# The last attention's first keys, query and row maxima, placed among the last batches of the dense layer before it

## The edit

The attention gets a reference to the phase before it (`before=ffn2`), and the dense layer one to the attention (`following`). The dense layer's list now also holds steps of the attention: keys and query of batch 0 at places 2.3 to 2.48, the two `half` loads of unit 0 at 2.32 and 2.49, the clearing of two of the three pairs of `kst`/`qst` buffers at 2.26 and 3.03, the load of unit 1 at 3.05, the 32 maxima of unit 0 at 2.67 to 3.75, the table warm-up at 3.55, and the closing and turning of the maxima at 3.75 and 3.85. Every engine of the dense layer hands these steps to the attention's own code. The dense layer's last batch has its normalisation at 0.2 to 1.0, its split and logits at 1.92 to 1.98 and its four `f2_hidden` steps at 2.12 (2.74 before). From the first maximum on, its steps take turns on banks 0 to 3 of PSUM (0 to 7 before), the maxima on the pairs 4/5 and 6/7. The attention's list begins with four value steps (seven before); nine stand in unit 0's cycle (six before), and all 32 maxima of unit 1 stand there too (25 before), as does `fold`. The buffers are laid out in another order, so that those written early lie over ones of the dense layer that have been read by then; waits guard them.

```diff
     def work(self, sc, mine):
...
+        late_qst = c.sbuf(sc, "qst", [P, HALVES, SEQ], F32R)
+        self.probs = slots(6)
+        self.vt = c.sbuf(sc, "vt", [P, len(KEY_CHUNKS), HEADS, VW])
+        if self.softmax:
+            self.accs = c.sbuf(sc, "accs", [P, BANK])
+            self.rden = c.sbuf(sc, "rden", [P, 12, GROUP])[:, 0:4, :]
         self.qp = c.pair(sc, "qp", [P, KC, SEQ])
-        self.vt = c.sbuf(sc, "vt", [P, len(KEY_CHUNKS), HEADS, VW])
+        self.qst = [c.sbuf(sc, "qst", [P, HALVES, SEQ], F32R), late_qst]
         self.kst = [c.sbuf(sc, "kst", [P, HALVES, CTX], F32R) for _ in range(3)]
...
     def cycle_maxima(self, u, i):
...
+        if self.before and u == 0:
+            first = 7 * i if i < 4 else 28 + 4 * (i - 4)
+            return self.max_steps(1)[first:first + 7] if i < 4 else (self.max_steps(1)[28:] if i == 4 else self.max_steps(2)[5 * (i - 5):5 * (i - 5) + (5 if i < 6 else 2)])
...
     def slot_steps(self, u, i):
...
         if g == 0:
-            if i < 6:
+            if self.before and b == 0:
+                steps += self.value_steps(b, 4 + 2 * i, min(6 + 2 * i, LAST_KC + 1))
+            elif i < 6:
                 steps += self.value_steps(b, 7 + i, 8 + i)
...
     def plan(self, mine):
...
+        if self.before:
             put([("ones", f, 2)], -1.1, -1.1)
+            put(self.value_steps(0, 0, 4), -0.3, -0.2, misc)
+        else:
+            (the prelude, as before)
         if self.biased:
-            put([("fold", f)], -0.22, -0.22, between)
+            at = 0.3 if self.before else -0.22
+            put([("fold", f)], at, at, between)
...
+    def steps_ahead(self):
+
+
+        f = self.f
+        first, second = [self.key_steps(0, cc) + self.query_steps(0)[cc:cc + 1] for cc in range(HALVES)]
+        placed = [(2.260, ("ones", f, 0)), (3.03, ("ones", f, 1))] + spread(first, 2.3, 2.310)
+        placed += [(2.320, ("half", f, 0, 0))] + spread(second, 2.47, 2.480) + [(2.490, ("half", f, 0, 1)), (3.05, ("unit", f, 1))]
+        placed += spread(self.max_steps(0), 2.67, 3.75) + [(3.550, ("warm", f))]
+        return placed + [(3.75, ("max_close", f, 0)), (3.85, ("max_turn", f, 0))]
...
 class FeedForward2:
     def work(self, sc, mine):
...
-            ready = self.norm.steps(f, g) if g in mine else []
+            ready, made = self.norm.steps(f, g) if g in mine else [], g == BATCH - 1
             split = [("h_split", f, g), ("logits", f, g)]
-            if g:
+            if made:
+                placed += spread(ready, 0.2, 1.0) + spread(split, 1.92, 1.980)
+                ready = []
+            elif g:
                 ready += split
...
-            placed += spread(hidden, 0, 0.25) if g == 0 else spread(hidden, g - 0.26, g - 0.25)
+            placed += spread(hidden, 0, 0.25) if g == 0 else spread(hidden, 2.12, 2.130) if made else spread(hidden, g - 0.26, g - 0.25)
...
-        self.order = in_order(placed)
-        banked = ("logits", "f2_hidden", "f2_shared", "f2_routed", "n_turn")
+        self.order = in_order(placed + self.following.steps_ahead())
+        banked, late, pairs = ("logits", "f2_hidden", "f2_shared", "f2_routed", "n_turn"), Ring(*range(4)), Ring(4, 6)
         for step in self.order:
-            c.number(step, ring if step[0] in banked else None, 2 if step[0] == "f2_hidden" else 1)
+            if self.following.owns(step):
+                if step[0] == "max":
+                    ring = late
+                self.following.number_ahead(step, ring, pairs)
+            else:
+                c.number(step, ring if step[0] in banked else None, 2 if step[0] == "f2_hidden" else 1)
...
+    def wait_rows_read(self, e):
+        e.wait_ge(*self.rows_read(BATCH - 1))
+        self.wait_hidden(e, BATCH - 1)
+
+    def wait_hidden_read(self, e):
+        k, v = self.c.at(("f2_routed", self.f, TILES - GROUPS - 1, E2 // 2 - 1))
+        e.wait_ge(self.c.filled(k), v)
+
+    def wait_weights_read(self, e):
+        e.wait_ge(self.c.sem("f2_lo"), len(self.parts))
+        k, v = self.c.at(("logits", self.f, BATCH - 1))
+        e.wait_ge(self.c.drained(k), v)
```

More of the change, by code:

```diff
@@ L375, with __init__ @@
 class Attention:
-    def __init__(self, c, norm, f, tag, softmax, biased, after=None, following=None):
+    def __init__(self, c, norm, f, tag, softmax, biased, after=None, following=None, before=None):
         self.c, self.norm, self.f, self.tag, self.softmax, self.biased, self.after = c, norm, f, tag, softmax, biased, after
-        self.following = following
+        self.following, self.before = following, before
+        self.beside, self.seconds, self.last_max, self.split_n = {}, set(), {}, {}
+        self.one_bank = ("keys", "query", "values", "proj", "fold", "turn_acc", "turn_ctx", "max", "max_turn", "n_turn", "scores")
+        self.one_bank += after.BANKED if after else ()
         self.past = (0, 4, 6).index(f)
-        self.wide = 1 if softmax else 2
+        self.wide, self.acc = (1, 3) if softmax else (2, 6)
     def head(self, g, h):
@@ L406, in work, with slots @@
         c, f = self.c, self.f
+        def slots(n):
+            return [c.sbuf(sc, "probs", [P, self.wide, BANK]) for _ in range(n // self.wide)]
+        late_qst = c.sbuf(sc, "qst", [P, HALVES, SEQ], F32R)
[4 more added lines that the diff above has]
+            self.rden = c.sbuf(sc, "rden", [P, 12, GROUP])[:, 0:4, :]
         self.qp = c.pair(sc, "qp", [P, KC, SEQ])
[L408 removed]
+        self.qst = [c.sbuf(sc, "qst", [P, HALVES, SEQ], F32R), late_qst]
         self.kst = [c.sbuf(sc, "kst", [P, HALVES, CTX], F32R) for _ in range(3)]
[L410 to L411 removed]
+        self.probs += slots(PROBS - 6)
+        self.qst.append(c.sbuf(sc, "qst", [P, HALVES, SEQ], F32R))
         if self.softmax:
[L413 removed]
             self.crow, self.cT = c.sbuf(sc, "crow", [P, 4, DM]), c.sbuf(sc, "cT", [P, KC, SEQ])
@@ L509, in put @@
             placed.extend(spread(steps, begin, end))
-        if 0 in mine:
-            put(self.norm.steps(f, 0)[:8], -3.7, -3.6)
-            put(self.norm.steps(f, 0)[9:], -2.45, -2.4, turns)
         for b in mine:
@@ L516, in plan @@
                 put(self.norm.steps(f, b), GROUPS * (b - 1) + 0.05, GROUPS * (b - 1) + 0.9, misc)
[L517 to L531, removed]
@@ L532, in plan @@
-        put([("warm", f)], -0.29, -0.29)
-        if softmax:
-            put([("ones", f, 1)], -1.5, -1.5)
-            put([("ones", f, 2)], -1.1, -1.1)
[L536 to L540, removed]
+        if self.before:
+            put([("ones", f, 2)], -1.1, -1.1)
+            put(self.value_steps(0, 0, 4), -0.3, -0.2, misc)
+        else:
+            if 0 in mine:
+                put(self.norm.steps(f, 0)[:8], -3.7, -3.6)
+                put(self.norm.steps(f, 0)[9:], -2.45, -2.4, turns)
+            put(self.key_steps(0, 0), -3.5, -2.5, prelude)
+            put(self.query_steps(0)[:1], -2.35, -2.3, prelude)
+            put([("half", f, 0, 0)], -2.28, -2.28)
+            put(self.query_steps(0)[1:], -2.25, -2.2, prelude)
+            put(self.key_steps(0, 1), -2, -1.6, prelude)
+            put([("half", f, 0, 1)], -1.25, -1.25)
+            for i, step in enumerate(self.value_steps(0, 0, 7)):
+                if i < 3 or not softmax:
+                    at = -1.5 + 0.5 * (i // 3) + 0.01 * (i % 3)
+                    put([step], at, at, first_values)
+                else:
+                    at = -1.06 + 0.2 * (i - 3)
+                    put([step], at, at, between)
+            put([("warm", f)], -0.29, -0.29)
+            if softmax:
+                put([("ones", f, 1)], -1.5, -1.5)
+                put([("ones", f, 2)], -1.1, -1.1)
+                put(self.max_steps(0) + [("max_close", f, 0)], -1.2, -0.2, first_maxima)
+                put(self.max_steps(1)[:2], -0.2, -0.15, maxima)
+                put([("max_turn", f, 0)], -0.14, -0.14, misc)
+                put(self.max_steps(1)[2:7], -0.13, 0, maxima)
+            put([("unit", f, 1)], -1.1, -1.1)
@@ L568, in plan @@
         self.order = in_order(placed)
-        one_bank = ("keys", "query", "values", "proj", "fold", "turn_acc", "turn_ctx", "max", "max_turn", "n_turn", "scores")
-        one_bank += self.after.BANKED if self.after else ()
-        self.exp_n, self.split_n, self.beside, seconds, last_max, n = {}, {}, {}, set(), {}, 0
+        self.exp_n = {}
         for step in self.order:
[L573 to L593, removed]
@@ new lines, in plan, with number @@
+            self.number(step, ring[step])
+            if step[0] == "scores":
+                self.exp_n[step] = len(self.exp_n)
+    def number(self, step, ring):
+        c, kind = self.c, step[0]
+        c.number(step, ring if kind in self.one_bank else None)
+        if kind == "max" or kind == "scores" and self.wide > 1:
+            second = c.at(step)[0] + 1
+            if second not in self.seconds:
+                self.seconds.add(second)
+                self.beside[step] = second, c.visits[second]
```

(268 more changed lines are left out.)

456 lines of the change are left out of this document (127 added, 329 removed).

## The computation

```python
# layer 2, feed-forward: T = 4 * 512 rows, E = 8 experts, two of them weighted
shared_out = _swiglu(fx @ w_shared_in) @ w_shared_out
probs = jax.nn.softmax(fx @ w_gate + gate_bias, axis=-1)
top_val, top_idx = jax.lax.top_k(probs, 2)
hid = _swiglu(fx @ w1_shared)
for e in range(8):
    routed_out = routed_out + wdense[:, e:e + 1] * (hid @ w2[e])
x = x + shared_out + routed_out

# layer 3, attention: h = layernorm(x), 16 heads of 16, 1601 context rows
q = h @ Wq.T + bq;  k = ctx @ Wk.T + bk;  v = ctx @ Wv.T + bv     # split into heads
scores = einsum('bhqd,bhkd->bhqk', q * SCALE, k)
x = x + softmax(scores, axis=-1) @ v @ Wo.T + bo                  # heads joined
```

## Baseline

| | |
|---|---|
| median of 3 runs | 2703.34 us (2701.74 to 2707.09) |
| the profiled execution | 2698.66 us, its span 2696.8 us |
| TensorE busy in the span | 2542.6 us (94%) |
| VectorE busy | 1635.1 us (61%) |
| ScalarE busy | 1572.6 us (58%) |
| GpSimd busy | 332.6 us (12%) |
| mean granted TensorE clock | 0.966 |

### Its profile

The page is one execution under the profiler, slowest core; times in us unless marked ns, Lnnn a source line. Parts: engine busy times, 40 slices in busy tenths (PEclk is TensorE's granted clock), DMA queues, the critical chain, the costliest instruction groups (busy, mean ns, idle before and its releaser), DMA issues.

```text
span 2696.8 us, 46494 instructions
## 1 busy us (share of the span) xinstructions
PE 2542.6 (94%) x18464; PEld 1260.1 (47%) x18464; DVE 1635.1 (61%) x2983; ACT 1572.6 (58%) x2691; POOL 332.6 (12%) x286
## 2 busy tenths in 40 slices
PE   7999999999898779999899999989989999999987
PEld 3434344343476667776233333258733343434433
DVE  6878888878377664432121221146777888878854
ACT  1777777877501111111678879842238778777773
POOL 2010100100014211111010110012211001010001
PEclk7999999999999889999999999999979999999998
DMA  5433343321300001001845635310052442333400
GB/s 122 74 37 38 62 49 63 48 31 22 103 1 16 1 16 55 1 1 37 125 50 74 73 63 68 66 52 1 1 73 50 50 75 32 43 60 42 47 1 32
DMA packets 68637, 125.13 MB, mean 46 GB/s; under 512 B 20980, under 2 KB 45631, under 8 KB 64967
## 3 DMA queue, kind: packets, MB, share of 16 engines
q1 hardware_dynamic: 67270, 119.73, 29.1%
q10 hardware_dynamic: 1152, 2.44, 0.3%
HBM read 41.59 MB, written 2.10 MB: 16 GB/s over the span
## 4 chain that ended last, share of the span: by engine, by line
PE 54%; DVE 5%; ACT 3%; SPq 2%; issue 2%; ACTq 0%; POOL 0%; DMA 0%; POOLq 0%; DVEq 0%
PE psum L203 24%; PE psum L749 13%; PE psum L214 9%; PE psum L2116 7%; ACT probs L817 2%; DVE mpart L939 2%; SPq L1061 1%; PE psum L2109 1%; PE psum L309 1%; SPq L1062 0%; PE psum L759 0%; DVE stats L336 0%; DMA qst<-qp_lo 0%; ACTq L1062 0%; ACTq L1061 0%
## 5 line engine op out<-in xcount | busy, mean ns | idle before, releaser
L817 ACT ACTIVATE probs<-psum 128x512 f32<-128x512 f32 (+3 forms) x2080 | 1266.0, 690 | 267.8 <-PE psum L203 259.2
L939 DVE TENSOR_REDUCE mpart<-psum 128x2 f32<-128x804 f32 x1024 | 971.8, 991 | 224.8 <-PE psum L203 212.2
L749 PE MATMUL psum<-probs,vt 128*17 128x512 f32 (+1 forms) x4992 | 649.9, 599 | 3.8 <-ACT probs L817 3.1
L203 PE MATMUL psum<-qst,kst 64*128 64x512 f32 (+3 forms) x2496 | 607.7, 440 | 18.1 <-ACT probs L817 7.8
L203 PE MATMUL psum<-kst,qst 62*128 62x402 f32 x2048 | 473.0, 413 | 26.6 <-DVE mpart L939 23.8
L203 PEld LDWEIGHTS psum<-qst,kst 64*128 64x128 f32 (+3 forms) x2496 | 284.5, 182 | 382.9 <-issue 196.9
L203 PEld LDWEIGHTS psum<-kst,qst 62*128 62x128 f32 x2048 | 228.7, 192 | 302.8 <-DVE mpart L939 188.3
L749 PEld LDWEIGHTS psum<-probs,vt 128*17 128x17 f32 (+1 forms) x4992 | 92.3, 96 | 211.8 <-issue 176.0
L214 PE MATMUL psum<-wv,ctxT 128*32 128x256 f32 (+1 forms) x2448 | 170.1, 397 | 0.8 <-DVE kp_lo L920 0.8
L214 PE MATMUL psum<-ctxT,wk 128*32 128x512 f32 (+1 forms) x1536 | 147.9, 510 | 10.7 <-DMA ctxT<-in_ctxT 8.1
L2161 ACT ACTIVATE inner<-psum 128x512 f32<-128x512 f32 x32 | 19.1, 597 | 211.7 <-PE psum L2116 211.7
(11 more groups left out here) (340 smaller groups left out, 2637.2 us busy)
## 6 DMA issues: line engine op xcount, KB each, us to landing
kst<-kp_hi SPq DMA_DIRECT2D x144, 200.1 KB, 5.9
ctxT<-in_ctxT SPq DMA_DIRECT2D x36, 512.0 KB, 5.4
kst<-kp_lo SPq DMA_DIRECT2D x72, 200.1 KB, 5.4
qst<-qp_hi SPq DMA_DIRECT2D x144, 64.0 KB, 4.6
kst<-kp_hi SPq DMA_DIRECT2D x84, 100.1 KB, 2.9
qst<-qp_lo SPq DMA_DIRECT2D x72, 64.0 KB, 5.1
kst<-kp_lo SPq DMA_DIRECT2D x42, 100.1 KB, 3.0
stage<-in_L_ffn_W SPq DMA_DIRECT2D x16, 256.0 KB, 3.9
```

Of the source, the lines that this page charges most:

```text
L203: last = e.matmul(dst, lhsT, rhs, start=i == 0, stop=i == len(pairs) - 1)
L749: t = e.matmul(c.bank(self.acc)[32 * h:32 * h + VW, :], self.vt[0:kn, kc, self.head(g, h), :], p[0:kn, h % self.wide, :], start=kc == 0, s ...
L817: e.activation(self.probs[n % slots][0:kn, :, :], c.psum[0:kn, k:k + self.wide, :], ACT.Exp if softmax else ACT.Sigmoid, scale=DH ** -0.5) ...
L939: e.tensor_reduce(self.mpart[:, :, p * (SEQ // P) + qt, i], c.psum[:, k:k + 2, 0:MAX_WIDTH], AX.X, ALU.max).then_inc(c.drained(k), 1)
```

## Measured

Run time stayed within half a per cent, down by 0.29%.

| | before | changed |
|---|---|---|
| median | 2704.57 us (2696.81 to 2707.09, 8 runs) | 2693.30 us (2690.22 to 2703.08, 8 runs) |
| ratio, 95% interval | 1 | 0.9971 (0.9957 to 0.9984): 7.8 us less, 4.3 to 11.6 |
| span of the profiled execution | 2696.8 us | 2688.4 us |
| TensorE busy, mean granted clock | 2542.6 us, 0.966 | 2537.3 us, 0.972 |

The kernel is faster by 0.29%. To see where, both traces are cut at the same work: from the first `silu` of the dense layer to the first evacuation of the attention's accumulator, which ends unit 0. Those stretches are 263.0 us before and 255.6 us after, so 7.4 us of the gain lie in them. The changed execution entered the stretch 2.7 us earlier, after code that is the same in both, and took 1.7 us longer from its end to the end of the span (651.6 us for 649.9).

What follows compares the result with a forecast made beforehand. TensorE was taken to bound the dense layer's end, VectorE's reduces to pace the prelude's last 45 us. The sum -24 + 7 + 3 = -14 us gave 2689 us, between 2679 and 2701.

Steps and rivals of the forecast that it cites:

- 24 us can be won at most: Attention's prelude, 1946 to 2010 us: TensorE's work at full clock is 40.2 of 64 us, so 24 us is the most winnable.
- 7 us of waits in the dense layer, since VectorE is over its limit there: Dense layer under the maxima: VectorE 60 us against TensorE 56, over by 4 us, plus 3 us for waits in bursts.
- 3 us more in unit 0: Unit 0's cycle: seven more maxima and three more value steps bring VectorE from 35.4 of 42 us to about its limit.
- What could have turned it round: Dense layer: waits for VectorE bring TensorE's clock to 0.62, its matmuls take up to 25 us longer, about 2706 us; slower 0.06.

## Review

### Why the time came out a little above the forecast

I forecast 2689 us, 14 us less than before; the ratio gives 7.8 us less, and the trace 7.4 us in the stretch that the change touches. The direction was right, and so was the mechanism in the main: work paced by VectorE, laid where VectorE had room. The size was about half, because what TensorE's low clock cost before was put too high.

**The main cause of the gain.** Before, two pieces of the last attention's prelude stood by themselves: 18.8 us of keys and query, and 38.8 us of maxima, in which VectorE was busy 36.8 us and TensorE worked at a granted clock of 0.64. The change lays both under the dense layer. With only the keys and the query moved, and the dense layer's last batch in its new order, the stretch around the change (from the dense layer's first `silu` to the end of the attention's unit 0) took 258.8 us for 263.0, all of it idle TensorE time (18.3 to 14.2 us). The maxima brought it to 255.6 us, all of it TensorE's busy time, which fell from 244.6 to 238.5 us for the same work as the clock in the place of the maxima rose from 0.61 to 0.97, while its idle time rose again to 17.1 us. When the reduces of the maxima were made shorter in the kernel before, the clock rose from 0.64 to 0.80 and the 38.8 us became 29.8, with the same TensorE instructions: it was VectorE's pace that made the stretch long and its mean clock low.

**Where the rest of the expected gain went.**

- *"24 us can be won at most."* This is the step that failed, in one of its two terms. The prelude from 1946 to 2010 us had 10 us of idle TensorE, and that was won (9.7 us). I added 14 us for the clock: 36.6 us of busy time, times 1 - 0.62. Over the whole stretch busy time fell by 6.2 us, not 14, for three reasons that overlap. First, the matmuls of the maxima do not follow the clock in full. In the old prelude a `max` step's pair of them, standing alone, took 0.45 us at a clock of 1.00 and 0.70 us at 0.50, a factor of 1.56 and not 2. By busy time one matmul took 281 ns at the stretch's mean clock of 0.64 (22.2 us for 79) and 218 ns in the changed kernel (33.5 us for 154): 5.0 us less for the 79, where 1 - 0.64 of 22.2 us would be 8.0. The value steps do follow it: 16 of their matmuls took 1.86 us and take 1.00. Second, the first pass of the dense layer's matmuls got 2.0 us slower with maxima in between. Third, the clock is not full in the new place either: it was at 0.50 from 1950 to 1953 us, and with shorter reduces, where it stayed at 1.00, busy time there was 3.0 us less. The Trainium skill, page "TensorE: Matmul & The Clock Gate", section "Single matmul latency", has this for a bf16 matmul on the full array: its fixed part is nearly the same in nanoseconds at either clock, and only the part by columns scales. As an estimate from its two forms, 402 columns take 517 ns at 1.2 GHz and 333 ns at 2.4 GHz, a factor of 1.55; the trace's factor of 1.56, for a pair of float32 matmuls on 62 rows each, agrees, while its times are longer.

  The rows behind these numbers: TensorE's maxima in the stretch of the maxima of the kernel before (1965.5 to 2004.3 us), then two `max` steps there, at a clock of 1.00 and of 0.50.

```profile
L203 PE MATMUL psum<-kst,qst 62*128 62x402 f32 x79 | 22.2, 586 | 8.1 <-DVE mpart L939 7.9 <-ACT vt L840 0.2
...
1971.09 0.45 PE L203 MATMUL psum<-kst,qst 62*128 62x402 f32 x2 [0.46 <-DVE mpart L939]
...
1979.00 0.70 PE L203 MATMUL psum<-kst,qst 62*128 62x402 f32 x2 [0.20 <-DVE mpart L939]
```

  Both pairs are followed by the next 0.90 us after their start: VectorE's reduces set that pace at either clock, so between two `max` steps the low clock only filled what TensorE would have waited (0.46 us before the first pair, 0.20 us before the second).

  A value step in the chain of waits (start, us, what), in the stretch of the maxima before, and behind the dense layer in the changed kernel:

```profile
1980.60 1.86 PE psum L214 x16
```

```profile
1990.28 1.00 PE psum L214 x16
```

- *"7 us of waits in the dense layer, since VectorE is over its limit there."* Right, and a little low: from the first reduce to the last add TensorE is idle 6.4 us of 59.5, with VectorE busy 92% (54.9 us, TensorE 53.1), and 1.9 us more ahead of the first maximum, whose pair of banks waits for a VectorE add that is late. With the reduces at 567 ns for 984 the 6.4 us fell to 1.2 and the kernel took 15.4 us less than the one before, with steps and banks untouched; the 1.9 us stayed. Four banks for the dense layer alone, with no maxima in it, left TensorE idle 0.5 us in 50.
- *"3 us more in unit 0."* Right: seven more maxima and three more value steps stand there, and idle time in it rose from 0.7 to 3.4 us, most of it for the reduces.
- *Not in the forecast:* the dense layer's batch 3 no longer waits 1.9 us for its rows, since they are normalised two batches earlier.

The sum as it was: busy time -6.2 us, idle time -1.2 us (9.7 us of the prelude and 1.9 us of the rows gone; 6.4 us and 1.9 us in the dense layer and 2.7 us in unit 0 new; 0.6 us less in small differences), together -7.4 us.

**What could have turned it round** was the clock: had the waits in the new place brought it to 0.62 as in the prelude, the dense layer would have lost more than was won. It was 0.97 there. (The time of about 2706 us that I gave this case doesn't follow from its 25 us: added to the forecast of 2689 us they make 2714.) The means of 0.64 and 0.97 are mixes of two levels. In the old prelude TensorE ran at 1.00 at first, busy 4.2 of 6.5 us, then at 0.50; it was back at 1.00 after 3 us without a wait, fell again after 3 us in which it was busy 1.3, and stayed at 0.50 up to 2010 us, some 6 us into unit 0. In the changed kernel it fell once, after two waits of 0.7 and 1.0 us within 3 us, and was back after 3 us of nearly unbroken work. The rows, of the kernel before, then of the changed one:

```profile
1965.50:1972.00 6.50, 4.22 (x34) 1.76 (x32) 6.47 (x8) 0.64 (x2) 6.50 (x6) 1.00 0.58 126
1973.00:1989.00 16.00, 14.15 (x80) 6.13 (x82) 14.46 (x16) 1.14 (x3) 0.95 (x2) 0.50 0.80 89
1990.00:1993.00 3.00, 1.34 (x8) 0.57 (x8) 3.00 (x5) 0.53 (x2) 0.00 (x0) 1.00 0.00 0
1994.00:2010.00 16.00, 14.30 (x57) 6.98 (x57) 14.47 (x19) 4.50 (x9) 0.00 (x0) 0.50 0.47 51
```

```profile
1923.10:1950.00 26.90, 24.33 (x114) 15.66 (x114) 25.93 (x48) 1.29 (x3) 3.66 (x2) 1.00 0.38 50
1950.00:1953.00 3.00, 2.89 (x7) 2.11 (x8) 2.68 (x6) 0.00 (x0) 0.00 (x0) 0.50 0.80 90
1954.00:1982.60 28.60, 24.88 (x123) 16.64 (x125) 25.98 (x53) 1.47 (x3) 1.01 (x1) 1.00 0.03 4
```

TensorE was idle 11% of the 59.5 us, and 22% of the 38.8 us of the old prelude; but with the shorter reduces that stretch had 21% at a clock of 0.80, so the share alone doesn't settle it. Why the clock stayed up, whether by fewer waits or by the long matmuls between them, was not tried by itself and stays open.

### What to carry to other kernels

Work of a waiting engine laid under a stage that another engine bounds is worth at most the idle and the slow-clock time that it leaves behind, and less what the host stage has no room for: add up both engines over the stretch of the new place (here 55 us of VectorE in 59.5) before moving. Split the move in the account too: here the keys and query, 15 us of TensorE work whose waits the host stage could fill, together with the new order of its last batch, gave 4.2 of the 7.4 us. And a low clock's cost is read from the same instructions at both clocks, not from busy time times the missing share, above all where matmuls are short or waited for.

### What the runs showed of the hardware

The granted clock of the maxima's stretch rose from 0.64 to 0.80 by nothing but shorter VectorE reduces; TensorE's 151 instructions in it were the same, and its idle share stayed near a fifth. A pair of the maxima's matmuls standing alone took 0.45 us at a clock of 1.00 and 0.70 us at 0.50, a ratio of 1.56, while value steps of 16 matmuls, streamed, went from 1.86 to 1.00 us. Where VectorE's reduces set the pace, one `max` step followed the other after 0.90 us at either clock.
